# Moving attention quarters between the routing slots, the gap and the tail of a fused block

**Trace summary.** How to read it: one execution, slowest core, us unless ns; L and a number is a source line. 1 busy time by engine, 2 the same in 40 slices (tenths; PEclk the granted TensorE clock), 3 DMA queues, 4 the chain that set the end, 5 groups by cost and what they waited for, 6 DMA issues and landing times.

```text
span 363.5 us, 9574 instructions
## 1 busy us (share of the span) xinstructions
PE 298.9 (82%) x2711; PEld 217.0 (60%) x2711; DVE 238.7 (66%) x1099; ACT 241.2 (66%) x837; POOL 187.9 (52%) x254
## 2 busy tenths in 40 slices
PE   0478688877777738899999999999999999998920
PEld 0356565655565525767777776767776777775600
DVE  2583598998988693576675666756767667567410
ACT  2533688888788622687877778787768787778400
POOL 8500341767557773045445454445454766566662
PEclk9996889989999955899999999999999999999975
DMA  5999960223222224466676666556655899677320
GB/s 162 336 277 263 364 230 17 104 89 105 80 98 89 104 105 131 128 178 196 179 210 193 185 199 176 166 153 178 167 162 154 201 214 230 181 200 165 75 26 4
DMA packets 59136, 58.80 MB, mean 162 GB/s; under 512 B 9559, under 2 KB 54727, under 8 KB 59084
## 3 DMA queue, kind: packets, MB, share of 16 engines
q1 hardware_dynamic: 49260, 39.19, 39.2%
q0 software_dynamic: 9824, 19.00, 17.4%
HBM read 34.93 MB, written 27.41 MB: 172 GB/s over the span
## 4 chain that ended last, share of the span: by engine, by line
PE 52%; DVE 18%; ACT 11%; issue 11%; POOL 4%; SPq 1%; DMA 1%; DVEq 0%; POOLq 0%; ACTq 0%
PE Y L1015 7%; PE S L1060 5%; PE X L1002 5%; PE X L992 4%; PE B L1035 4%; DVE probs L667 4%; PE Y L1070 4%; PE B L1083 4%; PE B L1095 3%; PE B L1038 3%; ACT probs L828 3%; POOL out L458 3%; ACT qT L817 3%; DVE st L480 2%; ACT xn L780 2%
## 5 line engine op out<-in xcount | busy, mean ns | idle before, releaser
L458 POOL DMA_INDIRECT out<-xin,sidx x96 | 95.2, 991 | 97.6 <-DVE xin L643 64.4
L828 ACT ACTIVATE probs<-probs,nmax 128x128 f32<-128x128 f32 x256 | 99.8, 395 | 26.3 <-DVE nmax L667 26.2
L437 POOL DMA_INDIRECT rows<-xin,pos_i x64 | 62.0, 969 | 60.9 <-DVE pos_i L561 24.2
L667 DVE CUSTOM_DVE_ANT_0 probs<-S,causal 128x128 f32<-128x128 f32 x256 | 58.6, 284 | 22.8 <-PE S L1060 19.3
L803 ACT ACTIVATE xT<-X 128x512 f32<-128x512 f32 x48 | 28.7, 597 | 35.3 <-PE X L992 34.6
L828 ACT ACTIVATION_READ_ACCUMULATOR probs<-probs,nmax 128x1 f32 x256 | 49.4, 193 | 0.0
L1015 PE MATMUL Y<-w_now,hT 128*128 128x512 f32 x96 | 49.2, 593 | 0.0
L1002 PEld LDWEIGHTS X<-xT,xin 128*64 128x64 f32 x384 | 20.0, 136 | 29.4 <-ACT xT L803 22.7
L634 DVE TENSOR_SCALAR xin<-xin 128x256 f32<-128x256 f32 x96 | 36.3, 419 | 0.0
L643 DVE SCALAR_TENSOR_TENSOR xin<-Y,xin 128x512 f32<-128x512 f32 x48 | 32.8, 682 | 4.9 <-PE Y L1015 4.5
L1002 PE MATMUL X<-xT,xin 128*64 128x128 f32 x384 | 31.6, 285 | 0.0
(11 more groups left out here) (157 smaller groups left out, 576.7 us busy)
## 6 DMA issues: line engine op xcount, KB each, us to landing
xin<-rows SPq DMA_DIRECT2D x96, 129.5 KB
xin<-in_x SPq DMA_DIRECT2D x16, 512.0 KB, 9.7
xin<-in_w SPq DMA_DIRECT2D x96, 64.0 KB
w_now<-in_w SPq DMA_DIRECT2D x96, 64.0 KB
rows<-pad SPq DMA_DIRECT2D x2, 2072.0 KB, 18.9
out<-xin,sidx POOLq DMA_INDIRECT x96, 2.9
rows<-xin,pos_i POOLq DMA_INDIRECT x64, 2.6
out<-att POOLq DMA_DIRECT2D x2, 512.0 KB
```

Of the source, the lines that this page charges most:

```text
L437: pool.indirect_dma_start(out=rows[:, :], out_offset=bass.IndirectOffsetOnAxis(ap=pos_i[:, n:n + 1], axis=0), in_=xin[:, k, r, :], in_offs ...
L458: pool.indirect_dma_start(out=out_rows[:, :], out_offset=bass.IndirectOffsetOnAxis(ap=sidx[:, s, t:t + 1], axis=0), in_=yb[:, s, t, :], in ...
L667: last = dve.tensor_tensor_reduce(probs[:, 4 * j + m, :], S[j][:, m * P:(m + 1) * P], causal[:, :], 1.0, HIGH, ALU.add, ALU.min, nmax[:, h ...
L828: last = act.activation(probs[:, 4 * j + m, :], probs[:, 4 * j + m, :], ACT.Exp, scale=-1.0, bias=nmax[:, h:h + 1], accum_out=psum[:, i % ...
```

**Starting point.**

| what | before |
|---|---|
| time, median of 3 (lowest to highest) | 363.67 us (362.98 to 366.26) |
| the profiled execution: time / span | 365.37 us / 363.5 us |
| busy TensorE / VectorE / ScalarE / GpSimd | 298.9 / 238.7 / 241.2 / 187.9 us |

**Reference program.**

```python
def reference(x, ...):                       # x: 4 x 2048 x 256, float32
    xn = layernorm(x)
    return x + attention(xn) + expert_ffn(xn)

def attention(xn):        # every 4th token of a segment of 512: 16 segments x 128 tokens
    xi = xn.reshape(b, s, 512, 256)[:, :, 0::4, :]
    q, k, v = split(xi @ w_in.T + b_in)      # 16 heads of 16
    p = softmax(causal(q @ k.T / 4))         # 128 x 128 per head
    return (p @ v) @ w_out.T + b_out         # added to those tokens only

def expert_ffn(xn):       # 8192 tokens, 32 experts, top 1
    e = argmax(xn @ router_w.T + router_b)
    h = relu(xn @ weights1[e] + bias1[e])    # 256 -> 64
    return relu(h @ weights2[e] + bias2[e])  # 64 -> 256
```

**Patch.** The slots 1 and 2 held three and two attention quarters; now every slot from 1 to 15 holds one, quarters -1 to 13. The others shift by three: quarter 14 runs by the last ranks, 15 inside `metadata`, 16 and 17 after it, 18 to 65 in the pairs, and 66 and 67 behind the last pair. The last two segments are added to the output in one transfer behind the last scatter. `metadata` is rewritten with fewer dependent steps. The filler of `rows` is issued behind the load of segment 7 instead of 4. The start rows of a tile no longer wait behind the weights of pair 0: its rows are loaded first, once all scatters are done (before, its weights went out when the first ten segments' rows had landed). GpSimd computes the scatter indices of pair n+1 ahead of its wait for pair n. The bias matmuls move from slot 2 to slot 3.

```diff
-QUARTERS = {s: [s + 1] for s in range(3, NSEG)}
-QUARTERS.update({1: [-1, 0, 1], 2: [2, 3]})
-LAST_RANKS = 17
-GAP = [18, 19]
-QUARTERS.update({NSEG + n: [20 + n] for n in range(NPAIR)})
-ADDED_AT = {30: (0, 4), 32: (4, 8), 34: (8, 11), 39: (11, 14), 44: (14, 15), 46: (15, 16)}
-WIDE = 20
+QUARTERS = {s: s - 2 for s in range(1, NSEG)}
+LAST_RANKS = 14
+GAP = [15, 16, 17]
+QUARTERS.update({NSEG + n: 18 + n for n in range(NPAIR)})
+TAIL = [66, 67]
+ADDED_AT = {30: (0, 4), 32: (4, 8), 34: (8, 11), 38: (11, 13), 42: (13, 14)}
+WIDE = 18
@@ sync
-            load_x(4)
+            for k in range(4, 8):
+                load_x(k)
             sp.wait_ge(pool_set, POOL_PAD)
             for fill in (...):
                 sp.dma_start(fill..., pad...)
-            for k in range(5, NSEG):
+            for k in range(8, NSEG):
                 load_x(k)
             sp.wait_ge(meta_done, 1)
+            for u in range(4):
+                sp.wait_ge(rows_out[u], 16 * (T // 4))
...
-                if n == 0:
-                    for u in range(4):
-                        sp.wait_ge(rows_early[u], 16 * EARLY)
-                    weights(n)
-                    for u in range(4):
-                        sp.wait_ge(rows_out[u], 16 * (NSEG - EARLY))
                 for t in range(2):
                     sp.dma_start(xg[:, s, t, :], rows[bass.ds(start, P), :])
-                if n:
-                    weights(n)
+                weights(n)
@@ gpsimd
             pool.wait_ge(again_done, 1)
+            index(0)
             for n in range(NPAIR):
                 s = n % NB
+                if n + 1 < NPAIR:
+                    index(n + 1)
                 pool.wait_ge(sidx_done, n + 1)
                 pool.wait_ge(y_done, n + 1)
...
+            add(NSEG - 2, NSEG)
@@ vector, metadata: 17 dependent steps, a quarter among them
+                step(dve.tensor_scalar(cnt_i[:, :, :], tot, float(P - 1), None, ALU.add))
+                step(dve.tensor_scalar(til_i[:, :, :], cnt_i[:, :, :], 7, None, ALU.arith_shift_right))
...
+                quarter(meta_quarter)
...
-            metadata()
-            for a in GAP:
+            metadata(GAP[0])
+            for a in GAP[1:]:
                 quarter(a)
...
             sums(NPAIR - 1)
+            for a in TAIL:
+                quarter(a)
@@ tensor
             totals()
             step_on(LAST_RANKS)
+            quarter(GAP[0])
             tables()
-            for a in GAP:
+            for a in GAP[1:]:
                 quarter(a)
...
             outputs(NPAIR - 1)
+            for a in TAIL:
+                quarter(a)
```

More of the change, by code:

```diff
@@ L40 @@
 SOON = 8
-EARLY = 10
 assert NTILE >= T + E - 1
-QUARTERS = {s: [s + 1] for s in range(3, NSEG)}
-QUARTERS.update({1: [-1, 0, 1], 2: [2, 3]})
-LAST_RANKS = 17
-GAP = [18, 19]
-QUARTERS.update({NSEG + n: [20 + n] for n in range(NPAIR)})
-ADDED_AT = {30: (0, 4), 32: (4, 8), 34: (8, 11), 39: (11, 14), 44: (14, 15), 46: (15, 16)}
-WIDE = 20
+QUARTERS = {s: s - 2 for s in range(1, NSEG)}
[5 more added lines that the diff above has]
+WIDE = 18
 assert min(ADDED_AT) >= (LOW // P + E - 1 + 1) // 2 + NB
@@ L72, in build @@
         iota = sb("iota", [P, 3 * E])
-        iota2 = sb("iota2", [P, 2 * E])
         rank = sb("rank", [P, E], BF16)
@@ L77, in build @@
         part128 = sb("part128", [P, 1])
+        part128m = sb("part128m", [P, 1])
         eps = sb("eps", [P, 1])
@@ L119, in build @@
         pos_i = sb("pos_i", [P, T], I32)
-        tot = sb("tot", [P, 2, E])
         cnt_i = sb("cnt_i", [P, 2, E], I32)
-        iota2_i = cnt_i[:, :, :].rearrange("p u e -> p (u e)")
         til_i = sb("til_i", [P, 2, E], I32)
@@ L126, in build @@
         cum = sb("cum", [P, 2 * E])
[L127 to L130, removed]
+        past = sb("past", [P, 1 + 2 * E])
         ohv = sb("ohv", [P, 2 * E])
         full = sb("full", [P, E])
-        down = sb("down", [P, E])
-        first_row = sb("first_row", [P, E])
         skip = sb("skip", [P, 2, E])
         local = sb("local", [P, 2, E])
[L137 to L140, removed]
+        facts = sb("facts", [P, 5, 2, E])
+        facts2 = xn1[:, 0, 0:2, :].rearrange("p r c -> p (r c)")[:, 0:10 * E].rearrange("p (f j) -> p f j", f=5)
+        tile_of = sb("tile_of", [P, 5])
+        tile_row = sb("tile_row", [P, 1])
         ohte = sb("ohte", [P, 3 * E])
@@ L180, in build @@
         at += 4 * D
-        assert at <= EARLY * R * ROW
+        assert at <= NSEG * R * ROW
         S = [ctx.enter_context(nc.psum_tensor(f"S{j}", [P, 512], FP32)) for j in range(4)]
@@ L223, in build @@
         pos_done = sem("pos_done")
-        rows_early = [sem(f"rows_early{u}") for u in range(4)]
         rows_out = [sem(f"rows_out{u}") for u in range(4)]
@@ L396, in _ @@
             step(pool.tensor_copy(ebase_b[:, :, :], ebase_f[:, :, :]))
-            for u in range(2):
-                step(pool.tensor_copy(facts[:, 2, u, :], experts_s[:, 0, :]))
-                step(pool.tensor_copy(facts[:, 3, u, :], iota[:, 0:E]))
+            for of, fact in ((2, experts_s[:, 0, :]), (3, iota[:, 0:E]), (4, experts_s[:, 1, :])):
+                step(pool.tensor_copy(facts[:, of, :, :], fact[:, None, :].broadcast_to([P, 2, E])))
             step(pool.iota(xin[:, :, :, D + 2].bitcast(I32), [[P * R, NSEG], [1, R]], base=0, channel_multiplier=R))
@@ L404, in _ @@
             step(pool.iota(part_i[:, :], [[0, 1]], base=0, channel_multiplier=1))
-            step(pool.iota(iota2_i[:, :], [[1, 2 * E]], base=0, channel_multiplier=0))
+            step(pool.memset(past[:, 0:1], 1.0))
             step(pool.tensor_copy(b_v_w[:, :, :], b_v_s[:, :, None].broadcast_to([P, C, P])))
@@ L411, in _ @@
             step(pool.tensor_scalar(part128[:, :], part_i[:, :], float(P), None, ALU.mult))
-            step(pool.tensor_copy(iota2[:, :], iota2_i[:, :]))
+            step(pool.tensor_scalar(part128m[:, :], part_i[:, :], float(P), -float(P), ALU.mult, ALU.add))
             pool.wait_ge(w_exp_in, 64)
@@ L439, in _, with index @@
                                                 in_=xin[:, k, r, :], in_offset=None)\
-                            .then_inc(rows_early[r] if k < EARLY else rows_out[r], 16)
-            def add(i0, i1):
-                pool.wait_ge(att_done, i1)
-                pool.dma_start(att_rows[:, i0:i1, :], att[:, i0:i1, :], accum_op=ALU.add).then_inc(added, 16)
-            pool.wait_ge(again_done, 1)
-            for n in range(NPAIR):
+                            .then_inc(rows_out[r], 16)
+            def index(n):
                 s = n % NB
@@ L453, in _, with add @@
                     .then_inc(sidx_done, 1)
+            def add(i0, i1):
+                pool.wait_ge(att_done, i1)
+                pool.dma_start(att_rows[:, i0:i1, :], att[:, i0:i1, :], accum_op=ALU.add).then_inc(added, 16)
+            pool.wait_ge(again_done, 1)
+            index(0)
+            for n in range(NPAIR):
+                s = n % NB
+                if n + 1 < NPAIR:
+                    index(n + 1)
                 pool.wait_ge(sidx_done, n + 1)
@@ L466, in _ @@
                     add(*ADDED_AT[n])
+            add(NSEG - 2, NSEG)
             for s in range(NB):
                 pool.wait_ge(scattered[s], 32 * (NPAIR // NB))
-            pool.wait_ge(added, 16 * len(ADDED_AT))
+            pool.wait_ge(added, 16 * (len(ADDED_AT) + 1))
         @block.vector
@@ L569, in step, with metadata @@
                 dve.wait_ge(dsp, ds[0])
-            def metadata():
-                dve.wait_ge(pool_set, POOL_ALL)
+            def metadata(meta_quarter):
+                dve.wait_ge(tr1_done, NSEG)
                 dve.wait_ge(tot_psum, 1)
[L574 to L581, removed]
-                ds[0] += 1
[L583 to L605, removed]
@@ new lines, in metadata @@
+                tot = Y[:, 1, 0:2 * E].rearrange("p (u e) -> p u e", u=2)
+                til_flat = til[:, :, :].rearrange("p u e -> p (u e)")
+                skip_flat = skip[:, :, :].rearrange("p u e -> p (u e)")
+                ohv_of = ohv[:, None, :].broadcast_to([P, 5, 2 * E])
+                step(dve.tensor_scalar(cnt_i[:, :, :], tot, float(P - 1), None, ALU.add))
+                step(dve.tensor_scalar(til_i[:, :, :], cnt_i[:, :, :], 7, None, ALU.arith_shift_right))
+                step(dve.tensor_scalar(til[:, :, :], til_i[:, :, :], float(P), None, ALU.mult))
@@ new lines, in metadata @@
+                step(dve.tensor_tensor(til[:, 1, :], til[:, 1, :], til[:, 0, :], ALU.subtract))
+                step(dve.tensor_tensor_scan(cum[:, :], til_flat, til_flat, 0.0, ALU.add, ALU.max))
+                dve.tensor_scalar(full[:, :], tot[:, 1, :], -float(P), 0.0, ALU.add, ALU.max).then_inc(dsp, 1)
+                dve.tensor_scalar(past[:, 1:], cum[:, :], part128[:, 0:1], None, ALU.is_le).then_inc(dsp, 1)
+                ds[0] += 2
+                step(dve.tensor_tensor(skip_flat, til_flat, cum[:, :], ALU.subtract))
@@ new lines, in metadata @@
```

(49 more changed lines are left out.)

**Predicted.** Three stretches bound differently: slots by a chain over TensorE, ScalarE and VectorE, a gap where the clock falls, pairs by full TensorE. Savings 10 + 3.5 - 5 + 3 - 2 = 9.5 us; predicted 354.5 us, 349 to 360.5 with 8 chances in 10.

**Effect.** New time over old: 0.984, so faster.

The changed kernel took 359.46 us (median of 4, 358.45 to 359.66) against 363.91 us (median of 4) for the kernel before; the ratio is 0.984, with a 95% interval of 0.9802 to 0.9878. By that ratio it was faster by 1.6% (the two medians alone give 1.2%), where 354.5 us had been forecast. Timed again later beside another set of runs of the kernel before, the same program took 356.22 us (353.85 to 359.37), ratio 0.9809 (0.9747 to 0.9871).

What follows compares the result with a forecast made beforehand.

Steps and rivals of the forecast that it cites:

- About 10 us are saved in the slots, and the later slots, whose mix is unchanged, keep it.: Slots: with one quarter each in slots 1 and 2, segment 2 and 3 transposes start earlier; about 10 us saved and kept.
- The filler ends 5 us later, but the row scatters waited there for positions anyway.: Slots: the filler ends some 5 us later, at no counted cost because row scatters waited for positions there anyway.
- The gap saves 3 to 4 us, so the pairs begin about 13.5 us earlier.: Totals to first pair: a quarter inside the tables fills TensorE's idle time, fewer chained steps; 3 to 4 us saved.
- Two more pairs carry a full quarter, one light one less: full pairs give back about 5 us.: Pairs, TensorE full: two more at 4.19 us each where light ones took about 3.2, one light one less; about 5 us lost.
- Indices made ahead shorten GpSimd's lag by 3 us, the late add costs 2.: End: indices made ahead cut the last scatter's lag by about 3 us; attention tail and late add cost about 2.

**Why the prediction was right in direction and too large.**

The main cause of the gain: three attention quarters no longer stand ahead of the routing in slots 1 and 2, so the totals of the routing came at 121.80 us instead of 130.84. Most of that is paid back by the same quarters in the gap and in the pairs. With the old schedule alone put back, the changed kernel took 361.84 us (0.9924 of before, against 0.984): about half of the gain is the schedule (2.5 of 6.0 us by these profiled spans, more against a second profile of the changed kernel, whose span was 352.0 us), the rest shorter tables and a GpSimd that no longer lags behind the last pairs. The time lies inside the forecast range although the gap came out the other way, partly because the pairs and the end erred in the other direction.

- **"About 10 us are saved in the slots, and the later slots, whose mix is unchanged, keep it."** Right in size, 9.0 us; in a second profile of the same program 13.9. It was not kept whole: the changed kernel was 13.0 us ahead at slot 3, 7.9 at slot 15 and 9.0 at the totals. The mix of the later slots is unchanged, but each slot holds the quarter three numbers lower, so that even slots now hold even quarters. Over slots 6 to 15 three profiles with the old alignment take 55.2 to 56.0 us, one of them the changed kernel with one quarter more in slot 1, and five with the new one 58.8 to 59.8, at much the same granted clock (0.94 to 0.97). In the second profile a higher clock early on (1.00 over 20 to 50 us, against 0.79) made up for it: 13.9 us ahead at slot 3 and still 12.7 at slot 15.
- **"The filler ends 5 us later, but the row scatters waited there for positions anyway."** The reason was wrong and the price of nothing stands as far as the rows show. By the profile the first scatter was released by the filler both times, at 35.75 us before and at 40.03 after; from 63.40 us on the scatters wait for positions again.
- **"The gap saves 3 to 4 us, so the pairs begin about 13.5 us earlier."** This step failed. The gap grew from 17.5 to 19.3 us, and the pairs began 7.2 us earlier. The shorter tables and what else stayed when the old schedule was put back did give 1.7 us (gap of 15.8), but the schedule cost 3.5. The number of quarters is only a part of that: with one quarter more in slot 1 and only quarters 16 and 17 in the gap it was still 17.7 us. So 1.7 us go with the third quarter and 1.9 with which quarters stand there and where, at half clock in most of the gap each time. The prediction took a quarter inside the tables to fill TensorE's idle time; it did not. TensorE still waited 1.38 us before the totals and 0.53, 0.72 and 1.54 us between the steps of quarters 16 and 17, the granted clock was 0.50 from 130 to 140 us (the 1.2 GHz level), and eight score matmuls took 2.08 us. When matmuls of no use filled those waits, the clock stayed at 1.00, the scores took 1.13 us, the gap was 17.1 us, and the kernel took 352.06 us (0.9627). Some of that comes from the early slots: from the metadata to the end the filled gap was worth 2.3 to 3.3 us against three profiles without it, in one of which the scores met the full clock as well (gap of 18.2 us). The Trainium skill, "TensorE: Matmul & The Clock Gate", Part 1 (The HAM clock gate), says that the throttled clock is the default and activity releases it; the two traces agree over this stretch, 0.50 without the filling and 1.00 with it.
- **"Two more pairs carry a full quarter, one light one less: full pairs give back about 5 us."** Right in kind, mis-sized: 3.4 us (202.6 against 199.2). The sum itself does not come out: two pairs at 4.19 instead of 3.2 us make 2.0, and 5 is reached only by adding a pair (2 x 4.19 - 3.2), while both kernels have 48. The lightest pairs were cheaper than 3.2: the last two sums followed at 2.13 and 2.18 us before, at 3.56 and 3.05 after. That 5 lay near 3.4 is luck.
- **"Indices made ahead shorten GpSimd's lag by 3 us, the late add costs 2."** The lag fell by 5.0 us (the last pair's first scatter began 5.9 us after the last sum, now 0.9), and from that scatter to the end, with the add behind it, it took 2.9 us more (12.2 instead of 9.3), net 2.1 where I had 1. The indices were not the larger part: with them back in their own pair the lag was 2.8 us in the one profile, and the time showed no loss (0.9787). That leaves the larger part to the two adds that moved out of the last four pairs; they were not tried alone.

The forecast sum was 9.5 us, the measured one 6.0 by span. The gap explains 5.3 us of error, less 1.6 in the pairs and 1.1 at the end that went the other way, plus 1.0 in the slots. What stays open: what decides the clock in the early slots, and why the alignment of quarters with slots costs about 3 us.

**What to carry to other kernels.**

Work that is moved has a price where it lands: forecast the sum over all stretches, here 9.4 us saved and 6.9 paid back, 3.4 of it in pairs where TensorE is full and 3.5 in a gap where it waits. Matmuls of no use held the clock where they stood in the waits themselves, and gave nothing behind the last quarter; real work with a chain of its own in the gap brought new waits and lengthened it. And before an idle engine's instructions are counted at their cost elsewhere, look at the granted clock of that stretch.

**What the runs showed of the hardware.**

One program showed two courses of TensorE's clock in its first 50 us. After the same 1.15 us of waiting, the same eight matmuls ran in 2.07 us in one profile and 1.16 in another; the granted clock over 45 to 50 us was 0.50 against 1.00, and the routing ended 4.8 us apart. Its executions spread from 353.85 to 359.66 us over two sets, as much as the whole gain. The Trainium skill, "TensorE: Matmul & The Clock Gate", Part 1 (The HAM clock gate), says that the number of slow matmuls at the start differs from run to run of one kernel; the two traces show such a difference too, but far behind the start. A difference of 1% between two programs with waits on TensorE needs the granted clock beside it before it is put down to the edit.
